# First feed-forward block: ACT's expansion of the down weights goes behind the modulation and the rounding of the gated products

**Trace summary.** One profiled execution on the slowest core, in us unless ns is written; L12 is line 12 of the kernel. 1 busy time (PEld: TensorE's weight loads), 2 busy tenths in 40 slices (PEclk: granted clock), 3 DMA queues, 4 the chain that ended last, 5 costly groups with the idle time before them and its releaser, 6 DMA issues. The chain is left out here.

```text
span 1123.7 us, 16766 instructions
## 1 busy us (share of the span) xinstructions
PE 1046.7 (93%) x5700; PEld 814.3 (72%) x5700; DVE 862.0 (77%) x1611; ACT 519.6 (46%) x850; POOL 231.1 (21%) x193
## 2 busy tenths in 40 slices
PE   4998999999999999678899999999999999999994
PEld 2756778877777777356687787887877878878883
DVE  4645687887788768978887887877878878788785
ACT  3534543525352533225546546465464464654532
POOL 0000020400120012204431231231322312313132
PEclk9998999999999999899999999999999999999997
DMA  9404211312231217313211021021030210200203
GB/s 348 184 21 165 94 54 63 136 57 95 94 104 58 95 60 278 114 43 109 57 79 38 1 85 39 1 85 39 2 122 1 85 37 1 85 1 6 80 1 122
DMA packets 29898, 88.13 MB, mean 78 GB/s; under 512 B 5236, under 2 KB 6644, under 8 KB 24312
## 3 DMA queue, kind: packets, MB, share of 16 engines
q1 hardware_dynamic: 26840, 72.22, 18.9%
q10 hardware_dynamic: 1968, 7.56, 1.8%
q0 software_dynamic: 1008, 7.34, 1.5%
HBM read 64.48 MB, written 22.63 MB: 78 GB/s over the span
## 5 line engine op out<-in xcount | busy, mean ns | idle before, releaser
L1621 DVE SCALAR_TENSOR_TENSOR acc<-bank,scale,acc 128x512 f32<-128x512 f32 x528 | 369.2, 745 | 111.6 <-PE bank L114 98.0
L114 PE MATMUL bank<-h_hi,gu_w 128*128 128x512 f32 x704 | 284.6, 404 | 10.3 <-DVE acc L1621 5.5
L114 PE MATMUL bank<-h_lo,gu_w 128*128 128x512 f32 x704 | 278.2, 395 | 0.0
L114 PE MATMUL bank<-down_w,hid_hi 128*128 128x512 f32 x704 | 217.4, 390 | 2.0 <-POOL hid_lo L1406 2.0
L1406 POOL TENSOR_TENSOR hid_lo<-gate,hid_hi 128x512 fp32r<-128x512 f32 x88 | 114.1, 1296 | 396.9 <-ACT hid_hi L1466 396.9
L114 PEld LDWEIGHTS bank<-h_hi,gu_w 128*128 128x128 f32 x704 | 132.8, 189 | 50.6 <-ACT h_full L1442 14.9
L114 PEld LDWEIGHTS bank<-down_w,hid_hi 128*128 128x128 f32 x704 | 131.7, 188 | 32.6 <-POOL hid_lo L1406 2.0
L114 PEld LDWEIGHTS bank<-h_lo,gu_w 128*128 128x128 f32 x704 | 133.1, 189 | 30.0
L114 PE MATMUL bank<-down_w,hid_lo 128*128 128x512 f32 x352 | 139.1, 395 | 0.0
L1466 ACT ACTIVATE hid_hi<-gate 128x512 fp32r<-128x512 f32 x88 | 55.7, 633 | 163.0 <-DVE gate L1604 160.5
L1498 ACT ACTIVATE acc<-bank,scale 128x512 f32<-128x512 f32 x176 | 111.1, 683 | 19.1 <-DVE x L739 12.3
(11 more groups left out here) (155 smaller groups left out, 1660.3 us busy)
## 6 DMA issues: line engine op xcount, KB each, us to landing
x_in<-x_after_attention SPq DMA_DIRECT2D x8, 1028.0 KB, 4.8
x_res<-x_after_attention SPq DMA_DIRECT2D x8, 1028.0 KB, 6.0
x_in<-in_x SPq DMA_DIRECT2D x8, 1024.0 KB, 4.9
x<-in_x SPq DMA_DIRECT2D x8, 1024.0 KB, 6.8
out<-o_sb POOLq DMA_DIRECT2D x7, 1024.0 KB, 8.7
words<-in_gu_down_words SPq DMA_DIRECT2D x22, 256.0 KB, 2.6
gate_up_values<-words SPq DMA_DIRECT2D x22, 256.0 KB, 2.0
gu_w<-gate_up_values SPq DMA_DIRECT2D x11, 512.0 KB, 10.0
```

Of the source, the lines that this page charges most:

```text
L114: last = nc.tensor.matmul(out, stationary, moving, start=start_first and i == 0, stop=stop_last and i == len(parts) - 1)
L1621: nc.vector.scalar_tensor_tensor(acc[s][u][:], part[(2 * g + u) % 4][:], scale[:, u, f, g:g + 1], acc[s][u][:], ALU.mult, ALU.add).then_in ...
```

**Timings so far.**

| quantity | before |
|---|---|
| median time of 3 runs | 1125.9 us |
| the profiled execution: time, span | 1125.39 us, 1123.7 us |
| mean granted TensorE clock | 0.979 |
| PE busy | 1046.7 us (93%) |
| VectorE busy | 862.0 us (77%) |
| ScalarE busy | 519.6 us (46%) |
| GpSimd busy | 231.1 us (21%) |
| first feed-forward block, from its first VectorE sum to its last expansion | 504.6 to 572.2 us |

**Computes.**

```python
x = x + ga * attention(layernorm(x) * (1 + ca) + sa)       # x: 4 x 1024 x 512
h = layernorm(x) * (1 + cb) + sb
gate_up = h @ dequant_fp4(gate_up_packed, gate_up_scales).T
gate, up = gate_up[..., :1408], gate_up[..., 1408:]
y = (silu(gate) * up) @ dequant_fp4(down_packed, down_scales).T
x = x + gb * y / sqrt(mean(y * y) + eps)
```

**Patch.** In the first block ACT's expansion of the next round's down weights moves from ahead of the modulation to behind the rounding of the previous round's gated product. GpSimd's order and VectorE's order are as before, and so is every instruction.

```diff
@@ scalar(act): emit @@
-                if first and f + 1 < FC:
-                    expand(f + 1)
                 if not last and TURN_AT <= f < TURN_AT + KC:
                     modulate(n + 1, f - TURN_AT, 0, 1 - par)
                 if f > 0 or not first:
                     hidden_hi(q - 1, 1 - s)
+                if first and f + 1 < FC:
+                    expand(f + 1)
                 if not first:
                     if f == LAG - 1:
```

**Estimate beforehand.** First-block rounds were taken as bound by the low half, 7.35 us or 7.75 with transposes; +2.5, -2.4 and +1.7 gave +1.8 us over nine rounds, the rest PE-bound and unchanged: 1127.9 us, range 1124.5 to 1131.5.

**After the run.** New time over old: 1.0022, so close to no change.

The kernel with the change takes 1128.89 us (median of 19 runs, 1126.77 to 1131.49) against 1127.06 us for the kernel before (19 runs on the same chip): a ratio of 1.0022, 95% interval 1.0013 to 1.0031, that is 1.5 to 3.5 us slower.

A forecast was written before the change was run, and what follows sets the result against it.

The forecast's parts named there:

- The stalls for `h_full`: First block, rounds with modulation: PE idles 1.2 us for its bank, 4.8 us in all; nearly all gone, h_full 1.1 us earlier.
- The chain that replaced them: From gated product's end through ACT, POOL's low half and PE: 3.95 us, making rounds 7.35 us, 7.75 with transposes.
- The sum: Nine first-block rounds: early three +2.5 us, four modulating rounds -2.4, last two +1.7; together +1.8 us.
- The way to a clearly slower time: First block: unpacking delays the low half 0.9 us in nearly every round, +8 us, 1136 us; slower by over 0.3%: 0.26.
- The way to a faster time: First block: low half doesn't hold PE, only stalls vanish, -4.5 us, 1121.4 us; faster by over 0.3%: 0.07.

**Why the prediction was right.**

The measured change is +0.22% (0.13 to 0.31), and 1128.9 us; forecast were 1127.9 us and a change of +0.18% from the 1125.9 us known then. It is the change that confirms the working: the level of the kernel before itself moved by 1.2 us, from 1125.9 us (3 runs) to 1127.06 us (19 runs), so the nearness of the absolute times says little.

**The cause.** The kernel became slower because the low half of the gated products came late. POOL makes it after its own subtraction for the next down weights, and that subtraction waits for ACT's expansion, which the change put behind the rounding. The first block is worked in 11 rounds, each of them timed here from VectorE's first pair of sums to the next round's. In the nine from the first to the tenth PE waited 5.9 us for the low half, 0.6 us before. With the change kept and POOL's two subtractions exchanged, these waits were gone, the nine rounds took 59.8 us instead of 68.9 (65.9 before the change), and the kernel took 1117.9 us: 0.74% less than before. With the expansion behind the modulation but ahead of the rounding they took 60.8 us and the kernel 1120.8 us, 0.58% less than before. So the place behind the rounding cost about 8 us of rounds (68.9 less 60.8), and the place behind the modulation gave 5.1 (65.9 less 60.8). Some 0.7 us of the 8 go with a stretch at half clock, told below.

**The stalls for `h_full`.** `h_full` is the second result of ACT's modulation, and its end frees a PSUM bank for PE. It was said that it would come about 1.1 us earlier and that PE's four waits of 1.2 us for the bank would go. They did: in round 6 `h_full` ended 0.98 us after the round's first pair of sums started instead of 2.23 us; the waits were 4.8 us before, none after, and PE's next group in the bank started 0.05 us after `h_full` ended. The gated product shrank from 1.47 to 0.68 us as foreseen, since POOL's subtraction no longer overlaps it.

**The chain that replaced them.** From the end of the gated product to PE's down product 3.95 us were summed from single durations; round 6 with the change shows 3.96 us (554.31 to 558.27). A round was to take 7.35 us, or 7.75 with the transposes of the next block; measured were 7.38 and 7.83. In round 6 all of the difference is in the last step, from PE's down product to the next round's first pair: 1.87 us, where 1.8 was taken. The same bound holds whether a round was long or short before, which is why the change helps in rounds 4 to 7 and hurts elsewhere. With the change in rounds 4 to 7 alone the nine rounds were 2.1 us shorter and the kernel 0.31% faster than before; with it in the other rounds alone they were 5.4 us longer and the kernel 0.35% slower.

**The sum.** Forecast was +1.8 us for the nine rounds, measured +3.0. That is one trace; its 3.0 us lie in the interval of the whole kernel, 1.5 to 3.5. Of the missing 1.2 us, 0.7 lie in round 2, which took 8.04 us instead of 7.35. It was the one round that was not bound by the low half: PE was busy throughout and did not wait for it. The granted clock there was 0.80 on average: PE ran its matmuls every 0.43 us from 520.6 to 523.9 us, at the lower of its two levels (1.2 GHz), instead of every 0.23 us (2.4 GHz). The clock was no term of the sum, and whether such a stretch falls into this round in every execution is not known. The other 0.5 us are errors of 0.02 to 0.1 us in each of the eight other rounds.

This stretch and the wait ahead of it are seen in the windows of the kernel with the change (length, then busy time and instructions of PE, PE's weight loads, VectorE, ACT and POOL, then the granted clock, the share of the DMA engines and their GB/s):

```profile
513.40:520.77 7.37, 4.14 (x14) 2.44 (x15) 6.49 (x11) 3.64 (x6) 4.43 (x4) 0.99 0.20 54
520.77:528.81 8.04, 8.04 (x29) 6.37 (x29) 5.74 (x10) 3.76 (x6) 3.84 (x4) 0.80 0.16 50
```

Two matmuls inside the stretch, from PE's timeline:

```profile
522.66 0.63 PE L114 MATMUL bank<-h_hi,gu_w 128*128 128x512 f32 x1
523.09 0.63 PE L114 MATMUL bank<-h_lo,gu_w 128*128 128x512 f32 x1
```

PE was busy 4.14 of the 7.37 us before the clock fell, with waits of 1.57 and 1.81 us among them. Whether that called for it is not shown. Before the change PE was busy 4.13 of 6.16 us in the same round and kept its clock; and with the change outside rounds 4 to 7 alone the clock fell already ahead of the wait for the low half, after one of 2.05 us for VectorE. The Trainium skill, "TensorE: Matmul & The Clock Gate", section "HAM oscillation — how this bites in real kernels", says of a kernel with DMA waits between its bursts of matmuls that each wait sends the clock back to half. One wait here agrees: in both kernels PE waits 4.03 us for VectorE's first sums of the block, and its matmuls then start every 0.43 us, until 510.64 us before and 509.95 us after. The waits that section tells of are longer than the 1.81 and 2.05 us in question, so it does not settle them.

**The rivals.** The way to a clearly slower time was that VectorE's unpacking of the down weights would hold up the low half by 0.9 us in nearly every round. It was the other way round: POOL's low half had started 0.04 to 0.24 us earlier, and the unpack was the one that was held: its first instruction took 1.33 to 1.53 us instead of 0.48 in seven of the eight rounds that had one. That delay lay off the path: round 9 has no unpack and took 7.39 us all the same, and with POOL's subtractions exchanged the unpack was still held, 0.82 to 1.03 us, in rounds in which, but for the first, PE was busy throughout. The way to a faster time, that the low half has room so that PE would not wait for it, fell by PE's 5.9 us of waits.

**What to carry to other kernels.**

Before an operation is moved back on one engine, find the operation that consumes its result on another engine, and look at what that engine has queued behind the consumer. All of that moves back too, though it never needed the operation: the low half here needed neither the expansion nor the subtraction ahead of it. Compare the new chain with the length of each kind of round by itself, since here it took a wait of 1.2 us out of four rounds and put waits into the others. The way out is a place where the engine waits anyway (here between the modulation and the rounding, 0.58% faster than before), or a change of the second engine's order together with the first's (0.74% faster).

**What the runs showed of the hardware.**

In these traces, where a POOL instruction and a VectorE product or shift both work on SBUF operands, the one that starts second is held. VectorE's product takes 0.68 us alone and 1.47 us when POOL's subtraction runs already (549.80 us, before); when the product comes first, the subtraction grows from 1.30 to 1.59 us (549.74 us, in the kernel with the expansion between modulation and rounding). The held product ended 0.54 us after the subtraction, and it takes 0.68 us alone. Where both started within 0.01 us of each other, it was POOL that was held, though its recorded start is the earlier one. The rows are from the kernel before:

```profile
519.27 1.84 POOL L1378 TENSOR_TENSOR down_w<-down_full,down_w 128x512 fp32r<-128x512 f32 x1 [0.74 <-ACT down_w L1424]
519.28 0.68 DVE L1604 TENSOR_TENSOR gate<-gate,acc 128x512 f32<-128x512 f32 x1
...
549.46 1.27 POOL L1378 TENSOR_TENSOR down_w<-down_full,down_w 128x512 fp32r<-128x512 f32 x1 [0.74 <-ACT down_w L1424]
...
549.80 1.47 DVE L1604 TENSOR_TENSOR gate<-gate,acc 128x512 f32<-128x512 f32 x1
```

VectorE's int32 shift takes 0.48 us alone, and with the change it took 1.50 us when it began 0.05 us behind POOL's low half, while that low half took its 1.27 us:

```profile
517.91 1.27 POOL L1406 TENSOR_TENSOR hid_lo<-gate,hid_hi 128x512 fp32r<-128x512 f32 x1
...
517.96 1.50 DVE L1539 TENSOR_SCALAR raw<-raw,shift_sb 128x512 int32<-128x512 int32 x1
```

VectorE's sums with one operand in PSUM are not held: in the kernel before a pair took 1.41 us from 543.19 us on, with POOL's low half running beside it from 543.67 us, as pairs did elsewhere without it. The Trainium skill, "SBUF — State Buffer", section "SBUF: two separate sides", describes a pair of ports that the two engines share as an exclusive lock: of a GpSimd instruction and a VectorE instruction that uses both port pairs or has two SBUF inputs, whichever starts first holds it for its whole length and the other waits. The numbers above agree in both directions, but for the start within 0.01 us, where the recorded starts do not tell who came first, and for the 0.14 us by which the held product ended sooner than a full wait would give (0.54 against 0.68).
